# A fused two-block transformer kernel on eight cores: another order of steps, the wfc split on the vector engine, the wproj split partly later

## The chip, the cores and the metric

The kernel runs on all 8 cores of one Trainium2 chip. Each core works on one sequence of 256 tokens, with the same weights, and the cores exchange nothing. The metric is the device time of the slowest core in microseconds; lower is better.

## What is computed

Four residual sub-layers on `x` of 256 x 256 (tokens x features), each on a layer norm of the running value:

```python
x = x + L0_attn_a(_layernorm(x), ...)   # a block of its own: attention with 16 query heads, one key/value head, then a GELU MLP
x = x + L0_ffn(_layernorm(x), ...)      # silu(x @ gate8 * gs) * (x @ up8 * us) @ down8 * ds, I = 768
x = x + L0_attn_b(_layernorm(x), ...)   # one head of width 256
x = x + L0_ffn(_layernorm(x), ...)      # the same weights again

# inside L0_attn_a
h = _ln(x, ln1_g, ln1_b)
q = (h @ wq + bq).reshape(B, S, 16, 16); kv = h @ wkv + bkv
scores = einsum('bshd,btd->bhst', q, k) * scale, causal; probs = softmax(scores)
x = einsum('bhst,btd->bshd', probs, v) @ wo + bo + res
h = gelu(_ln(x, ln2_g, ln2_b) @ wfc + bfc)        # 256 -> 1024
return h @ wproj + bproj + x

# inside L0_ffn: the weights go through 8 bits
wq = w.astype(float8_e4m3fn).astype(x.dtype)
```

All inputs are 32-bit floats.

## The kernel before

Everything stays in SBUF; the 8 PSUM banks are handed out by the table `BANK`. The order of the work on every engine comes from one list, `ORDER`: each engine walks it and does its part of each step, so a step's place in the list is its place in each engine's queue. A name is step.instance, and a third field gives the parts done there.

The steps the text speaks of, in order: `bn1, var1, ln1` statistics and normalised `hn`; `tr1` transposes, with the affine part into `in_full`, `in_hi`, `in_lo`; `k`, `q` projections; `selk`, `selq` copies of keys and queries into stacks `kst`, `qst` for the heads; `vp` transposes of V; `sm` scores whose row maxima DVE takes; `mt` transposes of the maxima, copied (negated) into `qst`; `st` transposed scores with the exponential on ScalarE into `probs`; `pv` probabilities times V; `raw`, `ta`, `nrm`, `ts` bring the result into `ao_hi`, `ao_lo`; `wo`; layer norm 2 and `tr2`; `fc` and `proj` with GELU between; `res2` the sum into `cur[2]`; layer norm 3; `gu` (gate and up), `down`, `sc3`, `res3`; layer norm 4, `g`, `cq`, `vw`, `sb`, `pt`, `out` for the second attention; layer norm 5, `gv`, `dv`, `sc5`, `res5`. `tw`, `mqk`, `wvo` prepare products of the second attention's weights; `warm.n` are matmuls of zeros.

A 32-bit product is made of two parts: each operand is split into a rounded `_hi` and a rest `_lo`, and TensorE multiplies hi by hi, hi by lo and lo by hi. Weights are split beside the main work, in chunks:

- `ACT_PREP` names what ScalarE splits and behind which step. For `wo`, `wfc`, `wproj` (`SHIFTED_LO`) it writes `_hi` and a negated copy into `_lo`, and GpSimd then issues a transfer that adds the raw weight to `_lo` (accumulating DMA, line 435).
- `DVE_PREP` names the four stages of the 8-bit rounding of `gate`, `up`, `down`, two chunks each of 128 x 768: `m` (mask of the exponent, L665), `g` (the grid, L670), `s` (subtract, L674), then GpSimd's accumulating DMA `b` (`POOL_PREP`, L446), then `c` (L678). `gate` and `down` share the tile `grid`, so `down.m` waits for `gate.b`.
- GpSimd issues these transfers in the order of `POOL_PREP`, all into one software queue. SyncE issues all loads of weights at the start.

TensorE's `proj` begins with `need("wproj")`, which waits for both halves of `wproj_lo`; `gu` needs both chunks of `gate` and `up`, `down` both chunks of `down`.

Of the kernel before, what the change touches and what calls it, by code (L numbers as in the profile page):

```python
# [57 lines left out]
    wo.0 bn2.0 wo.1 var2.0 bn2.1 var2.1 ln2.0 ln2.1 mqk.0 warm.4 tr2.0 wvo.0.0 tr2.1 wvo.0.1 warm.5
    fc.0 proj.0 warm.6 res2.0 bn3.0 var3.0 res2.1 bn3.1 ln3.0 var3.1 ln3.1 tr3.0 wvo.0.2 tr3.1 warm.7
    gu.0 down.0 sc3.0 res3.0 sc3.1 bn4.0 res3.1 var4.0 bn4.1 var4.1 ln4.0 ln4.1 warm.8 tr4.0 warm.9 tr4.1 cq.0  # L60
    g.0 cq.1 vw.0 sb.0 sb.1 vw.1 warm.10 pt.0 pt.1 out.0 bn5.0 out.1 var5.0 bn5.1 var5.1 ln5.0 ln5.1 warm.11 tr5.0 warm.12
# [7 lines left out]
WARM = [(0, 10), (2, 4), (5, 3), (0, 3), (0, 3), (0, 1), (0, 5), (0, 3), (7, 11),  # L69
        (5, 1), (6, 1), (7, 11), (5, 1), (0, 3)]  # L70
# [39 lines left out]
def build(nc, x, columns, rows, wq, wkv, wo, wfc, wproj, w_qk_t, w_v, w_out_t, gate_w, up_w, down_w, out):  # L110
    ctx = ExitStack()
    with ctx:  # L112
# [197 lines left out]
        NEXT_TABLE = {("st", 2): ACT.Gelu_apprx_tanh, ("proj", 0): ACT.Silu, ("down", 0): ACT.Exp, ("out", 0): ACT.Silu}  # L310

        def last_read(step, i, r):
# [74 lines left out]
        def _(sp):  # L387
# [6 lines left out]
            for i in range(HALVES):  # L394
                sp.dma_start(x_in[:, i, :], x[0, tokens(i), :]).then_inc(x_loaded[i], 16)
# [904 lines left out]
```

## Time and profile before

| | before |
|---|---|
| time, median of 3 runs | 103.63 us (103.62 to 104.34) |
| the profiled execution's own time | 102.5 us |
| its span on the slowest core, core 1 | 100.8 us (the cores: 98.0 to 100.8) |
| TensorE busy | 88.3 us, 88% |
| VectorE busy | 72.6 us, 72% |
| ScalarE busy | 58.2 us, 58% |
| GpSimd busy | 31.9 us, 32% |
| DMA, software queue (GpSimd) | 4.72 MB, 24.4% of 16 engines |
| DMA, hardware queue (SyncE) | 7.15 MB, 23.8% |

The warm-up matmuls of zeros (17.7 us) count as TensorE's work, so its 88% says little of what it could save. Transfers are busy in the first 60% of the span and absent behind it. The stages of core 1, read from the timeline: to the first row maximum 15.8 us, to the first `nrm` 31.6, to `fc` 43.2, to `res2` 54.6, to `gu` 61.8, to `sc3` 71.5, to `gv` 88.7, to the end 100.8.

### The profile page before, as it was taken

The numbers are of one execution on the slowest core, as the hardware profiler recorded it, in microseconds if no ns is written. First come the engines' busy times: TensorE is split into PE (matmuls) and PEld (weight loads), VectorE is DVE, ScalarE is ACT, GpSimd is POOL, SyncE is SP. The second block draws the span as 40 slices with busy tenths as digits, with TensorE's granted clock in tenths as the row PEclk, the third lists the DMA queues.
The fourth block names the chain that finished last, engine by engine and source line by source line (L and its number), as shares of the span: only waits on it lengthen the run. The fifth ranks groups of instructions, "written<-read, shape, count | busy, mean of one in ns | idle before, by whom it ended". The sixth has DMA issues, their size and how long they took to land. (4 is left out here: it accounts for less than half of the span.)

```text
span 100.8 us, 1735 instructions; the slowest of 8 cores (98.0 to 100.8 us)
## 1 busy us (share of the span) xinstructions
PE 88.3 (88%) x574; PEld 67.7 (67%) x574; DVE 72.6 (72%) x186; ACT 58.2 (58%) x123; POOL 31.9 (32%) x55
## 2 busy tenths in 40 slices
PE   5929998998699698999599999999989989999960
PEld 2215886765235466789499597999728957489950
DVE  5577537999998568499997854388674788738861
ACT  5245395789798999849960012468513357148700
POOL 6349820427662466156310250000043400400000
PEclk9995899999999999999999998599999999999998
DMA  4699999999849699953992008000000000000003
GB/s 65 136 304 235 318 334 272 349 302 262 254 89 184 133 200 204 211 98 76 196 191 56 0 10 156 0 0 0 0 0 0 7 0 0 3 0 0 7 0 104
DMA packets 6729, 11.98 MB, mean 119 GB/s; under 512 B 832, under 2 KB 4160, under 8 KB 6720
## 3 DMA queue, kind: packets, MB, share of 16 engines
q0 software_dynamic: 1584, 4.72, 24.4%
q1 hardware_dynamic: 5136, 7.15, 23.8%
q8 instruction: 5, 0.08, 0.3%
q14 instruction: 4, 0.03, 0.1%
HBM read 6.88 MB, written 0.26 MB: 71 GB/s over the span
## 5 line engine op out<-in xcount | busy, mean ns | idle before, releaser
L950 PE MATMUL bank<-zeros_b 128*128 128x512 bf16 x60 | 17.7, 427 | 2.1 <-DVE zeros_b L680 1.1
L455 POOL TENSOR_TENSOR rstd<-veps,neg_half 128x1 f32<-128x1 f32 x10 | 6.0, 617 | 30.1 <-DVE veps L716 30.1
L950 PEld LDWEIGHTS bank<-zeros_b 128*128 128x128 bf16 x60 | 6.0, 106 | 8.4 <-issue 2.6
L554 ACT ACTIVATE in_hi<-bank 128x256 fp32r<-128x256 f32 x6 | 2.3, 384 | 15.5 <-PE bank L972 15.5
L844 DVE SCALAR_TENSOR_TENSOR wfc_raw<-bank,columns,wproj_raw 128x256 f32<-128x256 f32 x12 | 5.8, 483 | 4.5 <-ACT wproj_raw L629 2.8
L629 ACT ACTIVATE wproj_raw<-bank,columns 128x256 f32<-128x256 f32 x12 | 5.7, 475 | 5.2 <-PE bank L897 4.9
L796 DVE TENSOR_REDUCE m<-bank 128x2 f32<-128x512 f32 (+1 forms) x12 | 7.5, 683 | 1.1 <-PE bank L1034 1.0
L586 ACT ACTIVATE probs<-bank 128x512 f32<-128x512 f32 x12 | 6.5, 599 | 1.1 <-PE bank L1060 0.9
L1060 PE MATMUL bank<-qst,kst 128*128 128x512 f32 x12 | 4.7, 459 | 1.4 <-DVE qst L776 1.0
L972 PE MATMUL bank<-ident,hn 128*128 128x128 f32 x16 | 3.4, 297 | 2.9 <-DVE hn L721 2.9
L496 POOL TENSOR_SCALAR_AFFINE_SELECT probs<-probs 128x512 f32<-128x512 f32 x6 | 4.4, 752 | 3.9 <-ACT probs L586 3.9
L972 PEld LDWEIGHTS bank<-ident,hn 128*128 128x128 f32 x16 | 1.7, 146 | 5.8 <-DVE hn L721 3.4
L897 PE MATMUL bank<-in_hi,gate_8bit 128*128 128x256 f32 x24 | 5.4, 309 | 0.0
L897 PE MATMUL bank<-in_lo,gate_8bit 128*128 128x256 f32 x24 | 5.4, 310 | 0.0
L897 PE MATMUL bank<-down_8bit,mid_hi 128*128 128x256 f32 x24 | 5.3, 280 | 0.0
L633 ACT ACTIVATE mid_hi<-wfc_raw 128x256 fp32r<-128x256 f32 x12 | 4.9, 411 | 0.6 <-DVE wfc_raw L844 0.6
L897 PE MATMUL bank<-down_8bit,qst 128*128 128x256 f32 x24 | 5.2, 279 | 0.0
L897 PE MATMUL bank<-wproj_hi,mid_hi 128*128 128x256 f32 x16 | 4.1, 286 | 1.2 <-DMA wproj_lo<-wproj_raw 1.2
L849 DVE TENSOR_TENSOR qst<-wfc_raw,mid_hi 128x256 fp32r<-128x256 f32 x12 | 5.0, 417 | 0.3 <-ACT mid_hi L633 0.3
L897 PE MATMUL bank<-in_lo,up_8bit 128*128 128x256 f32 x24 | 5.2, 302 | 0.0
L623 ACT ACT_TABLE_LOAD x4 | 5.1, 1283 | 0.1
L897 PE MATMUL bank<-in_hi,up_8bit 128*128 128x256 f32 x24 | 5.1, 298 | 0.0
(220 smaller groups left out, 267.3 us busy)
## 6 DMA issues: line engine op xcount, KB each, us to landing
wfc_raw<-in_wfc SPq DMA_DIRECT2D x1, 1024.0 KB, 12.6
wproj_raw<-in_wproj SPq DMA_DIRECT2D x1, 1024.0 KB, 15.9
wfc_lo<-wfc_raw POOLq DMA_DIRECT2D x2, 512.0 KB, 4.8
wproj_lo<-wproj_raw POOLq DMA_DIRECT2D x2, 512.0 KB, 5.6
gate_raw<-in_gate_w SPq DMA_DIRECT2D x1, 768.0 KB, 9.0
up_raw<-in_up_w SPq DMA_DIRECT2D x1, 768.0 KB, 13.9
down_raw<-in_down_w SPq DMA_DIRECT2D x1, 768.0 KB, 17.2
gate_raw<-grid POOLq DMA_DIRECT2D x2, 384.0 KB, 4.4
```

The costliest lines, as they stand in the source:

```text
L455: pool.tensor_tensor(rstd[:, i, c:c + 1], veps[:, i, c:c + 1], neg_half[:, :], ALU.pow)\
L586: act.activation(probs[i][:, r, :], bank(step, i, r)[:, :], ACT.Exp, scale=HD ** -0.5)\
L623: act.activation(scratch[:, :], ident[:, 0:1], NEXT_TABLE[key])
L629: act.activation(silu[:, S * t:S * t + S], bank(step, i, 2 * t)[:, 0:S], ACT.Silu, scale=col["gate_scale"][:, t:t + 1]).then_inc(silu_ok, 1)
L633: act.activation(mid_hi[:, t - 1, :], full[:, S * t - S:S * t], ACT.Copy).then_inc(fuse_hi, 1)
L796: dve.reduce_max(dst, src, axis=AX_X).then_inc(max_ok[i], 1)
L844: dve.scalar_tensor_tensor(out=full[:, f], in0=bank(step, i, 2 * t + 1)[:, 0:S], scalar=col["up_scale"][:, t:t + 1], in1=silu[:, f], op0=A ...
L849: dve.tensor_tensor(mid_lo[:, t - 1, :], full[:, S * t - S:S * t], mid_hi[:, t - 1, :].bitcast(F32), ALU.subtract).then_inc(fuse_lo, 1)
L897: ins = pe.matmul(o, sta, mov, start=(first and n == 0), stop=(last and n == len(products) - 1))
L950: pe.matmul(bank(step, i)[:, :], zeros_b[:, :], zeros_b[:, :].unsqueeze(1).broadcast_to([P, 4, P]), start=True, stop=True)
L972: ins = pe.transpose(bank(step, i)[:, P * k:P * k + P], src[:, P * k:P * k + P], ident[:, :])
L1060: ins = pe.matmul(b[:, :], keys, qst[:, 4 * g:4 * g + 4, tokens(min(i, 1))], start=True, stop=not masked)
```

## The change

The list `ORDER` and the tables beside it are rewritten, and some operations go to other engines:

- The two loads of x are one; `columns` is loaded before `wq`. DVE copies its selection matrices partly ahead of x and partly behind `ln1`. The affine part of the first half of `tr1` goes to DVE, `wq_lo` from GpSimd to DVE, `y` from DVE to GpSimd, `v_t` and the first of four `qst` copies from ScalarE to DVE.
- `k` is finished before `q` begins.
- Maxima of the two halves alternate, `pv.0` comes between parts of `st.2`, and nothing stands between the last maximum and `mt.2`'s copy on DVE.
- `wfc` is split whole on DVE (`h`, `l`), behind `mt.2` and `raw.0`; ScalarE and GpSimd have no part in it. ScalarE splits `wproj` 0 to 2 at the same place as before and 3 behind the first GELU chunk. `gate`'s and `up`'s rounding moves from the stretch of the exponentials to `fc`.
- `tw` moves behind `wo.1`, its two copies on ScalarE into `wvo`; `mqk` moves behind `proj` into bank 4, which `proj` used; the small bias products of `wvo` are in two parts, one behind `down`.
- `proj` waits for each half of `wproj_lo` apart. `down` and `dv` finish their first half of tokens earlier. Fewer matmuls of zeros.

```diff
-    sm.0.01 selq.0.3 sm.0.23 sm.1 mt.0 sm.2.01 st.0.01 sm.2.2 st.0.2 mt.1 sm.2.3 st.0.3 st.1.01 mt.2 st.1.23 st.2
-    pv.0 raw.0 pv.1 pv.2 ta.0 raw.1 ta.1 tw.0 warm.2 nrm.0 nrm.1 ts.0 ts.1 warm.3
+    sm.0.01 selq.0.3 sm.0.2 sm.1.0 sm.0.3 sm.1.123 mt.0 sm.2.0 st.0.01 sm.2.1 mt.1 sm.2.2 st.0.2 sm.2.3 st.0.3
+    st.1.0 mt.2 st.1.123 st.2.0 pv.0 st.2.123 raw.0 pv.1 pv.2 ta.0 raw.1 ta.1 nrm.0 nrm.1 ts.0 warm.10 ts.1
...
+ACT_PREP = {"start": ["wkv0"], "tr1.1": ["wq0"], "sm.1": ["wo0"], "ts.1": ["wproj0", "wproj1", "wproj2"],
+            "fc.0.0": ["wproj3"]}
...
-            for i in range(HALVES):
-                sp.dma_start(x_in[:, i, :], x[0, tokens(i), :]).then_inc(x_loaded[i], 16)
+            sp.dma_start(x_in[:, :, :], tiles(x[0, :, :])).then_inc(x_loaded, 16)
             load("wkv", raw["wkv"][:, :, :], tiles(wkv))
+            load("columns", col_table[:, :], columns)
             load("wq", raw["wq"][:, :, :], tiles(wq))
-            load("columns", col_table[:, :], columns)
...
+                if name == "wfc":
+                    whole, hi, lo = (chunk(t, n, CHUNKS[name]) for t in (raw[name], *w[name]))
+                    if stage == "h":
+                        dve.wait_ge(loaded[name], 16)
+                        dve.tensor_copy(hi, whole).then_inc(w_hi_ok[name], 1)
+                    else:
+                        dve.wait_ge(w_hi_ok[name], n + 1)
+                        dve.tensor_tensor(lo, whole, hi.bitcast(F32), ALU.subtract).then_inc(ready[name], 1)
+                    return
...
-                    need("wproj")
-
                     def whole(j, c):
+                        pe.wait_ge(lo_landed["wproj"][c // 2], 16)
                         pe.wait_ge(gelu_hi, c + 1)
...
-                    for t in range(MT_FF - 2):
-                        for j in range(HALVES):
-                            product(j, t, mid_hi, fuse_hi)
+                    for j in range(HALVES):
+                        for t in range(MT_FF + 1):
+                            if t < MT_FF and (j == 0 or t > 1):
+                                product(j, t, mid_hi, fuse_hi)
                             if t > 0:
-                                product(j, t - 1, mid_lo, fuse_lo)
```

VectorE, from the split `down_raw` work behind the last GELU rest to the sum `res2.0` (L813 before), as it stood. `qst<-wfc_raw` is the rest of the GELU output, `up_8bit` the last stage of a chunk of `up`:

```order
L835 TENSOR_TENSOR qst<-wfc_raw,mid_hi 128x512 [waits gelu_hi] x4
L678 TENSOR_SCALAR up_8bit<-up_raw 128x768 [waits rounded8_up_1]
L665 TENSOR_SCALAR grid<-down_raw 128x768 [waits rounded8_gate_1,loaded_down]
L670 TENSOR_SCALAR grid<-grid 128x768 [waits binade8_down]
L813 TENSOR_TENSOR gate_raw<-bank,base 128x256 [waits base2_ok_0,pe_done_0]
```

The same place now, from the last rest of the GELU output to the same sum (L855 now):

```order
L882 TENSOR_TENSOR qst<-wfc_raw,mid_hi 128x512 [waits gelu_hi]
L696 TENSOR_SCALAR probs<-up_raw 128x768 [waits loaded_up]
L701 TENSOR_SCALAR probs<-probs 128x768 [waits binade8_up]
L705 TENSOR_TENSOR up_raw<-up_raw,probs 128x768 [waits grid8_up]
L709 TENSOR_SCALAR gate_8bit<-gate_raw 128x768 [waits rounded8_gate_0]
L709 TENSOR_SCALAR gate_8bit<-gate_raw 128x768 [waits rounded8_gate_1]
L709 TENSOR_SCALAR up_8bit<-up_raw 128x768 [waits rounded8_up_0]
L696 TENSOR_SCALAR grid<-down_raw 128x768 [waits rounded8_gate_0,loaded_down]
L701 TENSOR_SCALAR grid<-grid 128x768 [waits binade8_down]
L705 TENSOR_TENSOR down_raw<-down_raw,grid 128x768 [waits grid8_down]
L696 TENSOR_SCALAR grid<-down_raw 128x768 [waits rounded8_gate_1,loaded_down]
L855 TENSOR_TENSOR gate_raw<-bank,base 128x256 [waits base2_ok_0,pe_done_0]
```

Ten operations now stand between the last GELU rest and the sum, where three stood; one waits for the first accumulating transfer of `up`.

GpSimd, behind its six selections on `probs` to the statistics of layer norm 3: the piece of the difference (- before, + now; lines without a sign are in both). `wproj_lo`, `gate_raw`, `up_raw`, `down_raw` are accumulating transfers.

```order
+L455 TENSOR_TENSOR rstd<-veps,neg_half 128x1 x2
+L435 DMA wproj_lo<-wproj_raw 128x1024
+L482 TENSOR_TENSOR base<-base,wo_raw 128x256 x2
 L446 DMA gate_raw<-grid 128x768 x2
-L435 DMA wfc_lo<-wfc_raw 128x1024 x2
-L446 DMA up_raw<-probs 128x768
 L435 DMA wproj_lo<-wproj_raw 128x1024
-L455 TENSOR_TENSOR rstd<-veps,neg_half 128x1 x2
-L478 TENSOR_TENSOR base<-base,wo_raw 128x256 x2
-L435 DMA wproj_lo<-wproj_raw 128x1024
```

Both transfers of `gate` now stand behind the sums into `base` in `fc`, and the second half of `wproj_lo` behind them.

VectorE in `gu`, the last operations before `sc3` (L905 now): `wfc_raw` is the product of gate and up, `qst` its rest, `down_8bit` the last chunk of `down`.

```order
L893 SCALAR_TENSOR_TENSOR wfc_raw<-bank,columns,wproj_raw 128x256 [waits silu_ok,pe_done_0]
L898 TENSOR_TENSOR qst<-wfc_raw,mid_hi 128x256 [waits fuse_hi]
L709 TENSOR_SCALAR down_8bit<-down_raw 128x768 [waits rounded8_down_1]
L898 TENSOR_TENSOR qst<-wfc_raw,mid_hi 128x256 [waits fuse_hi]
L905 TENSOR_TENSOR base<-bank,rows 128x256 [waits pe_done_0]
```

Before, the second `down_8bit` stood behind the third of the six products; now it stands behind the sixth.

## Rows read from the trace of the kernel before

**Rows 1.** Cores view: span and mean granted clock of the slowest core.

```profile
core 1: 100.8 us, clock 0.961
```

**Rows 2.** Timeline of core 1: start us, duration us, engine, line, operation, output<-input, count [idle before].

```profile
4.97 0.43 DVE L705 BATCH_NORM_STATS2 bnst<-x_in 128x6 f32<-128x256 f32 x1 [0.72 <-DMA x_in<-in_x]
...
14.01 1.56 ACT L574 ACTIVATE qst<-bank 96x512 fp32r<-96x512 f32 x3
...
15.76 2.10 DVE L796 TENSOR_REDUCE m<-bank 128x4 f32<-128x512 f32 x3 [0.54 <-PE bank L1034]
```

**Rows 3.** Tile view of x_in, core 1: issue to landing of the two loads.

```profile
DMA to landing us min/median/max: 2.0/2.9/3.7
```

**Rows 4.** Timeline of core 1, last maximum to first normalisation of the heads.

```profile
25.80 0.70 DVE L776 TENSOR_SCALAR qst<-bank 32x512 fp32r<-32x512 f32 x1
...
28.21 2.81 PE L1078 MATMUL bank<-probs,vaug 128*32 128x512 f32 x24
...
31.64 0.26 DVE L802 RECIPROCAL rden<-bank 128x16 f32<-128x16 f32 x1 [0.34 <-PE bank L1086]
```

**Rows 5.** Timeline of core 1, from there to the sum behind wo.

```profile
32.26 1.04 PE L1129 MATMUL bank<-ident,wqkb_raw 128*128 128x128 f32 x8
...
35.69 0.66 ACT L554 ACTIVATE ao_hi<-bank 128x256 fp32r<-128x256 f32 x2
...
37.72 0.42 DVE L813 TENSOR_TENSOR wo_raw<-bank,base 128x256 f32<-128x256 f32 x1
```

**Rows 6.** Timeline of core 1, fc and proj.

```profile
43.02 0.76 DVE L735 TENSOR_TENSOR in_lo<-in_full,in_hi 128x256 fp32r<-128x256 f32 x2
...
43.15 0.36 PE L897 MATMUL bank<-in_hi,wfc_hi 128*128 128x256 f32 x1
...
47.46 0.55 DVE L665 TENSOR_SCALAR grid<-down_raw 128x768 int32<-128x768 int32 x1
...
48.64 0.96 DVE L674 TENSOR_TENSOR down_raw<-down_raw,grid 128x768 f32<-128x768 f32 x1
...
49.52 0.68 DVE L818 TENSOR_TENSOR wvo_lo<-bank,wvo_hi 128x512 fp32r<-128x512 f32 x1
...
50.12 2.49 DVE L835 TENSOR_TENSOR qst<-wfc_raw,mid_hi 128x512 fp32r<-128x512 f32 x4
...
50.30 0.35 PE L897 MATMUL bank<-wproj_hi,mid_hi 128*128 128x256 f32 x1 [1.24 <-DMA wproj_lo<-wproj_raw]
...
54.60 0.42 DVE L813 TENSOR_TENSOR gate_raw<-bank,base 128x256 f32<-128x256 f32 x1 [0.46 <-PE bank L897]
```

**Rows 7.** Timeline of core 1, two issues of accumulating transfers by GpSimd.

```profile
35.67 1.20 POOL L446 DMA_DIRECT2D up_raw<-probs  x1
...
38.72 0.85 POOL L435 DMA_DIRECT2D wproj_lo<-wproj_raw  x1 [1.85 <-ACT wproj_lo L513]
```

**Rows 8.** Tile view of up_raw, core 1: its three transfers, the first load the longest.

```profile
DMA to landing us min/median/max: 4.9/6.5/13.9
```

**Rows 9.** Tile view of wproj_lo, core 1: its two transfers.

```profile
DMA to landing us min/median/max: 4.5/5.6/6.6
```

**Rows 10.** Tile view of down_raw, core 1: its three transfers.

```profile
DMA to landing us min/median/max: 3.8/4.3/17.2
```

**Rows 11.** Timeline of core 1, layer norm 3 to sc3.

```profile
58.66 1.84 PE L897 MATMUL bank<-columns,wqk 128*128 128x1 f32 x16
...
61.79 0.48 PE L897 MATMUL bank<-in_hi,gate_8bit 128*128 128x256 f32 x2
...
69.77 0.41 DVE L849 TENSOR_TENSOR qst<-wfc_raw,mid_hi 128x256 fp32r<-128x256 f32 x1
...
71.49 0.42 DVE L856 TENSOR_TENSOR base<-bank,rows 128x256 f32<-128x256 f32 x1 [0.73 <-PE bank L897]
```

**Rows 12.** Windows view, TensorE of core 1: window, length, busy (count), granted clock, DMA, GB/s.

```profile
62.00:64.00 2.00, 2.00 (x12) 0.56 0.26 48
```

**Rows 13.** Chain that ended last, core 1: the gate and up products of gv.

```profile
88.78 8.07 PE bank L897 x67
```

More of the change, by code:

```diff
@@ L54 @@
     bn1.0 bn1.1 var1.0 var1.1 ln1.0 ln1.1 warm.0 tr1.0 tr1.1 warm.1
-    k.0 q.0 selk.0 selq.0.012 vp.0
-    sm.0.01 selq.0.3 sm.0.23 sm.1 mt.0 sm.2.01 st.0.01 sm.2.2 st.0.2 mt.1 sm.2.3 st.0.3 st.1.01 mt.2 st.1.23 st.2
-    pv.0 raw.0 pv.1 pv.2 ta.0 raw.1 ta.1 tw.0 warm.2 nrm.0 nrm.1 ts.0 ts.1 warm.3
[L58 to L61, printed above, removed]
+    k.0 q.0 selk.0 vp.0 selq.0.012
+    sm.0.01 selq.0.3 sm.0.2 sm.1.0 sm.0.3 sm.1.123 mt.0 sm.2.0 st.0.01 sm.2.1 mt.1 sm.2.2 st.0.2 sm.2.3 st.0.3
+    st.1.0 mt.2 st.1.123 st.2.0 pv.0 st.2.123 raw.0 pv.1 pv.2 ta.0 raw.1 ta.1 nrm.0 nrm.1 ts.0 warm.10 ts.1
+    wo.0 bn2.0 var2.0 wo.1 tw.0 bn2.1 var2.1 ln2.0 ln2.1 warm.2 tr2.0 wvo.0.0 tr2.1 wvo.0.1 warm.4
+    fc.0 proj.0 warm.5 mqk.0 res2.0 bn3.0 var3.0 res2.1 bn3.1 ln3.0 var3.1 ln3.1 tr3.0 wvo.0.3 tr3.1 warm.7
+    gu.0 down.0 sc3.0 res3.0 bn4.0 sc3.1 res3.1 var4.0 bn4.1 var4.1 ln4.0 ln4.1 wvo.0.2 warm.8 tr4.0 warm.9 tr4.1 vw.0
+    g.0 cq.0 cq.1 sb.0 sb.1 vw.1 pt.0 pt.1 out.0 bn5.0 out.1 var5.0 bn5.1 var5.1 ln5.0 ln5.1 warm.11 tr5.0 warm.12
     tr5.1 warm.13
@@ L308, in build @@
         FFN = {"gu": 0, "gv": MT_FF}
-        NEXT_TABLE = {("st", 2): ACT.Gelu_apprx_tanh, ("proj", 0): ACT.Silu, ("down", 0): ACT.Exp, ("out", 0): ACT.Silu}
+        NEXT_TABLE = {("raw", 1): ACT.Gelu_apprx_tanh, ("proj", 0): ACT.Silu, ("down", 0): ACT.Exp, ("out", 0): ACT.Silu}
         def last_read(step, i, r):
@@ L427, in _, with prepare @@
             pool.memset(flat(vaug), 1.0).then_inc(m_clear, 1)
[L429 to L430 removed]
+            def prepare(work):
+                name, n = work[:-1], int(work[-1])
                 if name in SHIFTED_LO:
@@ L525, in _ @@
                 key = (step, i)
-                if step in AFFINE:
-                    if step == "tr1":
-                        act.wait_ge(loaded["columns"], 16)
+                if key == ("tr1", 1):
+                    act.wait_ge(loaded["columns"], 16)
+                    for k in range(KT):
+                        act.wait_ge(*done(key, k))
+                        act.activation(in_full[:, k, tokens(i)], norm_tile(step, i, k), ACT.Identity,
+                                       scale=col["ln1_g"][:, k:k + 1], bias=col["ln1_b"][:, k:k + 1]).then_inc(affine[i], 1)
+                    act.wait_ge(affine[i], KT)
+                    act.activation(in_hi[:, :, tokens(i)], in_full[:, :, tokens(i)], ACT.Copy).then_inc(affine_hi[i], 1)
+                if step == "tr2":
                     for k in range(KT)[i:]:
@@ L564, in _ @@
                                        bias=col["bq"][:, j:j + 1]).then_inc(q_hi_ok, 1)
-                    act.activation(v_t[VT, :], bank("k", 0)[VT, 0:S], ACT.Identity, bias=col["bkv"][VT, :])\
-                        .then_inc(vt_ok, 1)
                 if step == "selk":
@@ L571, in _ @@
                 if step == "selq":
-                    for r in parts or range(4):
+                    for r in [r for r in parts if r > 0]:
                         act.wait_ge(*done(key, r))
@@ L767, in _ @@
                         .then_inc(k_lo_ok, 1)
+                    dve.tensor_scalar(v_t[VT, :], bank("k", 0)[VT, 0:S], col["bkv"][VT, :], None, ALU.add)\
+                        .then_inc(vt_ok, 1)
                 if step == "q":
@@ L773, in _ @@
                                                  op0=ALU.add, op1=ALU.subtract).then_inc(q_lo_ok, 1)
+                if key == ("selq", 0) and 0 in parts:
+                    dve.wait_ge(*done(key, 0))
+                    dve.tensor_copy(qst[0:STACK, 0:2, :], blocks(bank(step, i, 0)[0:STACK, :], 2)).then_inc(qst_first, 1)
                 if step == "mt" and i == 2:
```

212 lines of the change are left out of this document (124 added, 88 removed), and 6 rows, old and new, of tables (BANK, DVE_PREP).

## The prediction

> **What bounds the kernel now.** I read the cores view first: the slowest core spans 100.8 us at a mean clock of 0.961 [rows 1]. Then the timeline of that core, looking at each stage for what ends the wait at its front; the chain view covers only the last quarter and is one unbroken alternation of TensorE and VectorE there, so it says little of the first three quarters, where the change is.
>
> To the first row maximum at 15.76 the chain is the landing of x (DVE idles 0.72 until 4.97), layer norm 1, k and q, and ScalarE's copies of about 0.52 each [rows 2]. From there VectorE sets the pace: twelve maxima, and behind them three operations on `gate_raw` before the copy at 25.80 that the last scores need. The exponentials end in a dense block of `pv` products (2.81 us) and the first reciprocal stands at 31.64 [rows 4]. Then ScalarE is the bound: the `ts` transposes begin behind `tw` (1.04 from 32.26) and the zeros behind it, at about 33.8, but ScalarE copies `ao_hi` only at 35.69, since it works off `wfc` and `wqk`. The sum behind `wo` stands at 37.72 [rows 5]. `fc` begins at 43.15, `proj` at 50.30 behind a wait of 1.24 on the second half of `wproj_lo`, and `res2.0` at 54.60, VectorE having idled only 0.46: in this stretch VectorE is nearly full [rows 6]. `gu` begins at 61.79, held by small bias products in TensorE's queue (16 in 1.84 us), and `sc3` stands at 71.49 [rows 11].
>
> **Part by part.** The sum is made against the profiled execution, span 100.8 and own time 102.5; its median is 103.63, 1.1 more, and I carry the difference in the span over to the median. All stage times are of core 1.
>
> To the first maximum. `v_t` and one of four `qst` copies leave ScalarE: two times 0.52 [rows 2], of which VectorE gets one copy back on the path, so about 0.5 is won. The single load of x: before, one half landed 2.0 after its issue and the other 3.7 [rows 3]; the whole can hardly land before the first nor much after the second. Both statistics now follow it, so the end is a loss of 0.3 if it lands at 4.97 as now, and a gain of 0.8 if early. `wq_lo` on DVE and `y` on GpSimd lie beside the products of k. I take -1.0 in all, between +0.2 and -1.5.
>
> First maximum to `fc`. (1) Without the three `gate_raw` operations the copy at 25.80 comes about 1.1 earlier, at the last maximum plus 0.8. ScalarE's queue of exponentials then is the limit, 0.5 earlier than before. `pv.0`, a third of the 2.81 us of products [rows 4], runs between exponentials instead of behind them. Together -1.0 for the reciprocal at 31.64 (ends -0.5 and -1.5). The `wfc` split is four times a cast and a subtraction of 128x512: the subtraction costs 0.62 (four in 2.49), the cast between two thirds of the 0.55 of a 128x768 operation and all of it [rows 6], so 4.0 to 4.7. It has some 5.4 us between that copy and the reciprocal, less 0.7 for the `att_raw` copy: hidden, or late by at most 0.4, which I take as zero. Had it no cover it would cost its whole 4 us. (2) `tw` and three matmuls of zeros no longer stand before `ts`: -1.35. (3) `ao_hi` waited 1.9 on ScalarE, now 0.4: -1.5. ScalarE's three chunks of `wproj` behind it take 3.1 and just end before `tr2` needs it. (4) the two `gate_8bit` operations ahead of the sum: -0.5. The rest up to `fc` is the same chain (5.43 from 37.72 to 43.15). Sum -4.35.
>
> `fc` to `res2.0`: here it is paid back. Before: 54.60 - 43.15 = 11.45, 0.46 of it idle [rows 6]. VectorE starts this stretch with `in_lo` and then loses `mqk_lo`, one `up_8bit` and one grid operation (1.7), and gains two masks and three grids (0.59 each by 47.46 to 48.64, which is one of each), three subtractions (0.88 by 48.64 to 49.52) and two `gate_8bit` (0.5): 2.95 + 2.65 + 1.0 = 6.6. That makes 11.0 - 1.7 + 6.6 = 15.9 if nothing waits. All ten operations behind the last GELU rest stand ahead of `res2.0`, and the seventh waits for `up`'s first accumulating transfer. GpSimd issues `gate`'s second transfer when its subtraction is done, 5.85 behind `fc`'s start (in_lo 0.6, then 0.59 + 0.88 + 0.59 + 0.59 + 0.6 + 0.62 + 0.88, and 0.5 that I allow for the operations that run beside GpSimd's sums, an estimate), then the second half of `wproj_lo`, then, at 9.2, `up`'s. A lone transfer of 384 KB lands 3.8 after its issue, one of 512 KB 4.5 [rows 9, 10]: 0.7 for 128 KB, so 2.1 and 2.8 of draining each when they queue. The other bound is `wproj_lo`'s first half, which landed at 38.72 + 6.6 = 45.3 behind `up`'s at 35.67 + 6.5 = 42.2: 3.1 for 512 KB [rows 7 to 9]. So `gate` lands at 9.65, `wproj_lo` at 12.45, `up` at 14.55 (15.1 by the other bound); then 0.5, 0.59, 0.59, 0.88, 0.59, and `res2.0` starts at 17.7 (15.9 to 18.3): +6.25. TensorE stops in `proj` at about 8.2, as the chunks of the second half need `wproj_lo`, and goes on at 12.45; at the pace of now (34 products from 50.30 to 54.45, 0.12 each [rows 6]) the 28 left end at 15.9, before the sum has run. At half the clock they would end at 18.4, still beside the second sum. What is late is VectorE, not TensorE.
>
> `res2.0` to `gu`: before 7.19 [rows 6, 11], because 20 small products stood before the last transpose. Now 8 of them do, and `mqk`'s eight larger ones, which cannot start before the sum as they take its bank, fit before the first transpose. The chain of sum, statistics, second `hn` (4.6), transpose and copy (1.1) gives 5.7: -1.5 (ends -1.7, and -0.7 if `mqk` comes at the low clock).
>
> `gu` to `sc3`: TensorE needs both `down_8bit`. The last now follows the rest at 69.77 [rows 11]: it ends near 70.7, 14 products of 0.12 follow, `sc3` stands at about 72.6 instead of 71.49. With `mqk_lo` and a `down_raw` subtraction ahead of the products: +1.2 (0.8 to 1.7). To `tr4`: bias products and 3 zeros in place of 11 zeros, and the second half of `down` ends later behind the first: +0.4. `g` to `dv`: other order, same work: 0. `dv`: four more products behind the end of the first half, so VectorE's last four operations start 0.35 earlier: -0.35.
>
> Sum: -1.0 - 4.35 + 6.25 - 1.5 + 1.2 + 0.4 - 0.35 = +0.65. Span 101.45, median 104.3.
>
> **Rivals.** *The debt is not called in.* If the accumulating transfers overlap and `up`'s first has landed when VectorE gets to it, `res2.0` stands at 15.9 and 1.8 is saved: 102.5. For it: nothing shows the software queue deeper than two transfers. Against it: up and wproj_lo landed 3.1 apart although issued 3.05 apart, and the second took 6.6 instead of 4.5 [rows 8, 9].
>
> *The clock holds in `gu`.* On core 1 the granted clock is 0.56 at 62 to 64 [rows 12], mostly the 1.2 GHz level, behind the small bias products. `gu` to `sc3` takes 9.70 there [rows 11] against 8.07 for the same products in `gv` [rows 13], about 1.5. If `mqk`, dense and now just ahead, keeps the clock up: 102.8. Against it: the longer silence of TensorE in `proj`.
>
> *The clock falls where it held.* TensorE now stands still from 8.2 to 12.45 in `proj` and again until the sum frees `mqk`'s bank. If it then runs at 1.2 GHz through `mqk` and `tr3`, or again behind the bias products now put before `tr4`, one more spell lies on the path: 1.5 by the same pair of rows, 105.8. It decides only if the low spell reaches past `res2.0`, since before that VectorE is later. For it: core 1 lost the clock at a lesser silence [rows 12]. Against: only a part of the 9.7 us stretch was low.
>
> By the Trainium skill, "TensorE: Matmul & The Clock Gate", section on HAM oscillation, a TensorE that waits for a transfer between two groups of products is throttled again and begins the next group cold. That speaks against this change; by it the last rival is the likeliest case, at 105.8. The fall in rows 12 follows small products and not a wait, so the trace bears it out only in part.
>
> **Chances.** Forecast as summed 0.44 (103.2 to 105.4); debt not called in 0.16; clock holds 0.14; clock falls 0.22; something else 0.04. A measurement of this kernel can tell about 1% from no change, 102.6 to 104.7. Faster: 0.10 and 0.07 from the two faster cases, whose times lie about that edge, 0.07 from the forecast's lower side with an early x, 0.03 from the rest: 0.27. Slower: 0.20 from the falling clock, 0.14 from the forecast's upper side, 0.01: 0.35. Same: 0.38. The range takes in both faster cases less 0.8 for an early x, and the falling clock with the slower draining: 101.7 to 106.2.
>
> **What would show it.** In the profile after: the first maximum 1 earlier; `fc`'s first product near 37.8; TensorE in `proj` idle for some 4 us until `wproj_lo`; VectorE waiting about 1.6 for `up`'s transfer and going straight from `down_raw` into `res2.0` near 55.5; `gu` near 61.2; `down` starting behind the last `down_8bit`. Wrong if `fc` starts later than 40 (the split was not hidden), if VectorE waits for TensorE at `res2.0` (then the debt is smaller), or if a low clock lies elsewhere than in `gu`.

## The result and the profile after

The changed kernel takes 105.19 us (median of 4, 104.81 to 105.24) against 103.62 (median of 4) for the kernel before: ratio 1.020, 95% interval 1.015 to 1.025. So it is slower, by 1.5 to 2.5%. The ratio is taken over the runs in which no half of the chip was slowed down, so it is not just the quotient of the two medians. The forecast was 104.3, which is 0.65 or 0.6% above the kernel before. The profiled execution spans 103.1 on its slowest core, where the one before had 100.8 [rows 1].

Cores view of the changed kernel: span and mean granted clock.
```profile
core 3: 103.1 us, clock 0.950
```
Timeline of core 3 up to the sum behind `wo`; these rows answer to [rows 2, 4, 5].
```profile
4.27 0.75 DVE L736 BATCH_NORM_STATS2 bnst<-x_in 128x6 f32<-128x256 f32 x2 [0.62 <-DMA x_in<-in_x]
...
14.24 5.69 DVE L838 TENSOR_REDUCE m<-bank 128x4 f32<-128x512 f32 x9 [0.96 <-PE bank L1084]
...
23.41 0.70 DVE L818 TENSOR_SCALAR qst<-bank 32x512 fp32r<-32x512 f32 x1 [0.75 <-PE bank L1093]
...
24.14 0.43 DVE L685 CAST wfc_hi<-wfc_raw 128x512 fp32r<-128x512 f32 x1
...
29.26 0.69 DVE L688 TENSOR_TENSOR wfc_lo<-wfc_raw,wfc_hi 128x512 fp32r<-128x512 f32 x1
...
29.87 0.25 DVE L844 RECIPROCAL rden<-bank 128x16 f32<-128x16 f32 x1
```
The first maximum stands at 14.24 (15.76 before). The `wfc` split fills VectorE from 24.14 until the reciprocal, without a gap before it: the split, not TensorE, releases the reciprocal.

Timeline of core 3, `fc` to `gu`; answers to [rows 6, 7, 11].
```profile
38.05 0.36 PE L941 MATMUL bank<-in_hi,wfc_hi 128*128 128x256 f32 x1
...
44.54 0.90 POOL L446 DMA_DIRECT2D gate_raw<-grid  x1 [2.28 <-DVE gate_raw L705]
...
45.42 0.89 POOL L435 DMA_DIRECT2D wproj_lo<-wproj_raw  x1
...
51.16 0.58 PE L941 MATMUL bank<-wproj_hi,mid_hi 128*128 128x256 f32 x1 [4.81 <-DMA wproj_lo<-wproj_raw]
...
53.17 0.56 DVE L709 TENSOR_SCALAR up_8bit<-up_raw 128x768 fp32r<-128x768 f32 x1 [2.20 <-DMA up_raw<-probs]
...
55.71 0.55 DVE L696 TENSOR_SCALAR grid<-down_raw 128x768 int32<-128x768 int32 x1
...
56.18 0.42 DVE L855 TENSOR_TENSOR gate_raw<-bank,base 128x256 f32<-128x256 f32 x1
...
57.84 0.42 DVE L855 TENSOR_TENSOR gate_raw<-bank,base 128x256 f32<-128x256 f32 x1
...
61.45 0.48 PE L941 MATMUL bank<-in_hi,gate_8bit 128*128 128x256 f32 x2
...
68.85 0.50 PE L941 MATMUL bank<-down_8bit,mid_hi 128*128 128x256 f32 x2 [1.48 <-DVE down_8bit L709]
```
Both waits that were forecast are there: TensorE 4.81 for `wproj_lo`, VectorE 2.20 for `up`'s transfer, and the first sum (56.18) follows directly on the last operation into `grid` (55.71). `down` starts behind the last `down_8bit`. `proj`, taken up again at 51.16 at half clock, ends at 57.4 on this core, so the eight products of `mqk` begin behind the first sum and TensorE does not stand still ahead of them.

Timeline of core 3, the stretch of `g`, and windows of its TensorE there (window, length, busy and count, granted clock, DMA, GB/s).
```profile
78.18 0.40 PE L941 MATMUL bank<-in_lo,mqk_hi 128*128 128x256 f32 x2
...
79.12 0.48 DVE L783 SCALAR_TENSOR_TENSOR mid_hi<-bank,shift,mid_hi 128x256 fp32r<-128x256 f32 x1 [0.16 <-ACT mid_hi L557]
...
79.53 0.27 DVE L877 TENSOR_SCALAR cq<-bank,shift 128x1 f32<-128x1 f32 x1
...
79.94 0.35 PE L941 MATMUL bank<-z_parts,in_hi 128*128 128x2 f32 x2 [1.02 <-DVE cq L877]
```
```profile
52.00:54.00 2.00, 2.00 (x11) 0.50 1.03 190
...
78.00:80.00 2.00, 0.97 (x10) 1.00 0.00 0
80.00:82.00 2.00, 2.00 (x14) 0.75 0.04 8
82.00:84.00 2.00, 2.00 (x11) 0.50 0.02 4
```
This was in no step of the prediction. `cq.1` now stands directly behind `cq.0` in the same bank, so TensorE waits until VectorE has read `cq.0`, which VectorE does only behind the two rests of `g`. Then the clock falls to its 1.2 GHz level (0.50) through the scores and `vw.1`. Five of the eight cores fell there (2, 3, 4, 6 and 7); on the other three the stretch from the exponential to `out` is 3.15 instead of 3.8.

The account, stage by stage, in us. Each column compares a core of the kernel before with one of the changed kernel. Those of the last column, core 4 before (mean clock 1.00) and core 5 after, lost no clock ahead of `fc`, in `gu` or in `g`.

| stage | predicted | core 1 before, core 3 after | core 4 before, core 5 after |
|---|---|---|---|
| start to first maximum | -1.0 | 15.76 to 14.24 | 14.56 to 13.75 |
| to `fc` | -4.35 | 27.39 to 23.81 | 27.38 to 23.80 |
| to `res2.0` | +6.25 | 11.45 to 18.13 | 11.44 to 18.10 |
| to `gu` | -1.5 | 7.19 to 5.27 | 7.19 to 5.27 |
| to `sc3` | +1.2 | 9.70 to 9.35 | 8.17 to 9.36 |
| to `gv` | +0.4 | 17.21 to 20.06 | 17.22 to 19.23 |
| to the last sum | -0.35 | 9.42 to 9.56 | 9.43 to 9.57 |
| sum | +0.65 | +2.3 | +3.7 |

The kernel before was itself slow by clock: core 1 [rows 12] and four more of its eight cores show the low level somewhere from 58 to 66. Its core 4, without it, ended its last sum at 95.39, core 1 at 98.12.

### The profile page after: what moved, and what is told of

It is laid out like the page before. It is cut to its first block, busy times and chain, and to the rows that moved or that the text cites. A ratio compares the mean times of both kernels' runs of the same rounds, so it can differ in the third digit from the quotient of the medians.

```text
span 103.1 us, 1707 instructions; the slowest of 8 cores (101.8 to 103.1 us)
## 1 busy us (share of the span) xinstructions
PE 86.6 (84%) x556; PEld 67.8 (66%) x556; DVE 78.1 (76%) x196; ACT 53.1 (52%) x113; POOL 32.1 (31%) x54
## 4 chain that ended last, share of the span: by engine, by line
PE 47%; DVE 32%; DMA 9%; issue 5%; ACT 3%; POOL 2%; POOLq 1%; DVEq 0%
PE bank L941 32%; DMA up_raw<-probs 5%; DMA x_in<-in_x 3%; DVE wfc_lo L688 3%; PE bank L1019 3%; PE bank L997 3%; DVE bnst L736 2%; PE bank L1093 2%; DVE gate_raw L705 2%; DVE grid L701 2%; DVE grid L696 2%; DVE hn L752 2%; DVE wfc_hi L685 2%; PE bank L1084 2%; DVE qst L882 2%
## 5 line engine op out<-in xcount | busy, mean ns | idle before, releaser
L997 PE MATMUL bank<-zeros_b 128*128 128x512 bf16 x42 | 13.2, 439 | 1.0 <-DVE zeros_b L711 1.0
L941 PE MATMUL bank<-wproj_hi,mid_hi 128*128 128x256 f32 x16 | 5.5, 359 | 4.8 <-DMA wproj_lo<-wproj_raw 4.8
L997 PEld LDWEIGHTS bank<-zeros_b 128*128 128x128 bf16 x42 | 4.4, 111 | 5.1 <-issue 2.2
L941 PEld LDWEIGHTS bank<-wproj_hi,mid_hi 128*128 128x128 f32 x16 | 4.1, 258 | 5.0 <-DMA wproj_lo<-wproj_raw 5.0
L606 ACT ACTIVATE mqk_hi<-bank 128x512 fp32r<-128x512 f32 x1 | 0.6, 597 | 11.3 <-PE bank L941 11.3
L941 PEld LDWEIGHTS bank<-down_8bit,mid_hi 128*128 128x128 f32 x24 | 4.3, 188 | 1.9 <-DVE down_8bit L709 1.7
L941 PE MATMUL bank<-wproj_lo,mid_hi 128*128 128x256 f32 x16 | 5.3, 349 | 0.0
L941 PE MATMUL bank<-in_hi,gate_8bit 128*128 128x256 f32 x24 | 4.9, 288 | 0.0
## 6 DMA issues: line engine op xcount, KB each, us to landing
wfc_raw<-in_wfc SPq DMA_DIRECT2D x1, 1024.0 KB, 15.1
down_raw<-in_down_w SPq DMA_DIRECT2D x1, 768.0 KB, 18.1
```

The costliest lines, as they stand in the source:

```text
L941: ins = pe.matmul(o, sta, mov, start=(first and n == 0), stop=(last and n == len(products) - 1))
L997: pe.matmul(bank(step, i)[:, :], zeros_b[:, :], zeros_b[:, :].unsqueeze(1).broadcast_to([P, 4, P]), start=True, stop=True)
```

## Experiments

Every kernel below was timed beside the kernel before on the same chip. What is compared is its ratio to that one, which is 1.020 for the changed kernel; the interval behind a ratio is the 95% interval. Cores differ in when they reach the first maximum, so times of two kernels are compared behind a common point, as a rule behind `fc`'s first product.

**A bank of its own for cq.1.**
```diff
-("cq", 0): 6, ("cq", 1): 6,
+("cq", 0): 6, ("cq", 1): 4,
```


> The changed kernel with one bank number altered: the second pair of cq products gets bank 4 (free since down) instead of bank 6, which the first cq still holds. Theory (the g stage is late because cq.1, now directly behind cq.0, waits until VectorE has read cq.0, and TensorE loses its clock over this silence): TensorE's wait of 1.02 before the second cq products is gone, the scores behind it start about 1.0 earlier, and the clock stays up through the scores and vw.1; the stretch from sc3 to the first product of gv falls from 20.06 to 18.5 or less, and the span from 103.1 to about 101.6. Rival (VectorE sets the pace there, since cq.0 and cq.1 stand behind the two rests of g in its queue and the first score maximum needs them all): the wait only moves behind the scores, sc3 to gv stays at 19.7 or more, span 102.7 or more. Second rival (the fall of the clock follows from something else, as the bias products before tr4): 1.0 is won and the clock still falls, span 102.1.

Measured: 103.19, ratio 1.008 (1.005 to 1.012), slowest span 101.7. Timeline of its core 3 (to compare with 78.18 and 79.94 above):
```profile
78.44 0.40 PE L941 MATMUL bank<-in_lo,mqk_hi 128*128 128x256 f32 x2
78.67 0.28 PE L941 MATMUL bank<-z_parts,in_hi 128*128 128x2 f32 x2
...
79.50 0.36 PE L941 MATMUL bank<-in_hi,mid_hi 128*128 128x256 f32 x1
```
The wait is gone, no core is below 1.00 from 74 to 86, and `sc3` to `gv` is 18.1 on every core (20.06 and 19.23). One number gives back 1.2% of the 2.0%. Both halves of the theory hold: 1.1 by the wait alone (19.23 to 18.1), 0.8 more by the clock on the cores that lost it. Against before (17.2), 0.9 is left in this stretch. The timelines of core 4 before and core 3 here place it: 0.25 more from `sc3` to the second transpose of layer norm 4, 0.4 from there to the first scores, 0.4 from the scores to `out`, and 0.15 less behind that. No experiment takes these apart.

**The second half of `wproj_lo` issued earlier.** GpSimd holds it behind `gate`'s second transfer, which waits for VectorE's subtraction (2.28 in the rows above).
```diff
-"fc.0": ["gate.b0", "gate.b1", "wproj1", "up.b0", ...
+"fc.0": ["gate.b0", "wproj1", "gate.b1", "up.b0", ...
```


> The changed kernel with GpSimd issuing the second half of wproj_lo between gate's two accumulating transfers and not behind both. Nothing else moves. Theory (VectorE's debt and its wait of 2.20 for up's transfer set res2.0, TensorE's wait in proj lies beside it): TensorE's wait in proj falls from 4.81 to about 1.3 (transfer issued at 42.4, landed near 47.5), but the four transfers behind each other land at most 1.2 earlier, so VectorE's wait for up falls from 2.20 to 1.0 at most and res2.0 comes from 56.18 to 55.0 at the earliest; the kernel gains 0 to 1.2. Rival (TensorE's wait for wproj_lo and its low clock in proj are what delays res2): the 3.5 that TensorE wins come through, res2.0 near 53, span near 100.5.

Measured: 105.89, ratio 1.037 (1.031 to 1.044): slower than the changed kernel, which neither theory had. Timeline and windows of its slowest core, 0:
```profile
47.48 0.39 PE L941 MATMUL bank<-wproj_hi,mid_hi 128*128 128x256 f32 x1 [1.59 <-DMA wproj_lo<-wproj_raw]
...
55.11 3.78 PE L941 MATMUL bank<-wqk 128*128 128x256 f32 x8 [3.83 <-DVE gate_raw L855]
```
```profile
52.00:54.00 2.00, 0.00 (x0) 0.82 0.66 123
54.00:56.00 2.00, 0.89 (x2) 0.50 0.02 5
```
Up to the sum the theory was right: TensorE's wait fell by 3.2, VectorE's for `up` from 2.20 to 1.10, and the sum stands 17.03 behind `fc` instead of 18.13. But TensorE, done with `proj` at 51, now stood still for 3.83 until the sum freed `mqk`'s bank, and took up `mqk` at half clock: its eight products took 3.78 (1.89 in the changed kernel). They stand directly ahead of the transposes of layer norm 3. In the changed kernel the standstill lay in `proj` and the slow group beside VectorE's work; here it lies on the path. All eight cores fell (0.50 somewhere from 53 to 63).

**The waiting cast later in VectorE's queue.**
```diff
-"gate.c1", "up.c0", "down.m0", "down.g0", "down.s0", "down.m1"]
+"gate.c1", "down.m0", "down.g0", "down.s0", "up.c0", "down.m1"]
```


> The changed kernel with one operation moved in VectorE's queue: the up_8bit that waits for up's first accumulating transfer stands behind the three operations on down's first chunk instead of ahead of them. No work is added or removed. Theory (only VectorE is late): the wait of 2.20 is covered by 2.1 of work, res2.0 from 56.18 to 54.3, the second sum at 55.9, gu 1.9 earlier, span near 101.2. Rival (TensorE, which resumed proj at 51.16 at half its clock and ended it at 57.4, is nearly as late): the first sum comes at about 54.7, but the second waits for TensorE and stands at 57.4 instead of 57.84, gu 0.4 earlier, span near 102.7.

Measured: 104.24, ratio 1.0175 (1.012 to 1.023), the rival's result. Timeline of its core 3:
```profile
54.05 0.42 DVE L855 TENSOR_TENSOR gate_raw<-bank,base 128x256 f32<-128x256 f32 x1 [0.29 <-PE bank L941]
...
56.99 0.42 DVE L855 TENSOR_TENSOR gate_raw<-bank,base 128x256 f32<-128x256 f32 x1 [1.18 <-PE bank L941]
```
VectorE is 1.6 earlier at the first sum (16.52 behind `fc` instead of 18.13), and then waits 1.18 for TensorE at the second, since `proj` ran at half clock from 50.7 on. `gu` gains 0.15 to 1.0, depending on how soon a core's clock came back. The gain in the median is inside the intervals.

**Both together.**

> The changed kernel with both edits: the second half of wproj_lo issued between gate's two transfers, and the waiting up_8bit behind the three operations on down's first chunk. Theory that two queues are late at about the same point (VectorE by up's transfer, TensorE by wproj_lo's): neither edit alone gives what both give; res2.0 at 54.1, the second sum at 55.8, gu about 2 earlier, span near 101.0. If VectorE alone is late this kernel equals the one with only the up_8bit moved; if TensorE alone is late it equals the one with only the transfers reordered.

Measured: 103.67, ratio 1.016 (1.009 to 1.023). The first sum stands at 53.45 and the second at 55.12, without a wait, and the spans tell the rest. Timeline of core 2, then the cores view (the other five cores have 99.3 to 100.0):
```profile
53.93 1.99 PE L941 MATMUL bank<-wqk 128*128 128x256 f32 x8 [2.65 <-DVE gate_raw L855]
```
```profile
core 3: 99.6 us, clock 1.000
core 4: 101.7 us, clock 0.966
...
core 7: 100.2 us, clock 0.983
```
So two queues were late, as thought: neither edit alone gives what both give, and on every core the second sum stands 2.3 earlier behind `fc` than in the changed kernel (17.5, not 19.8). The measured time hardly moves, as it is the slowest core's: TensorE stands still 2.6 before `mqk` on all cores, and cores 4 and 7 lost the clock behind it (`mqk` takes 2.78 and 3.66 there).

**Zeros in that standstill, without and with the bank.** Both kernels have the two reorderings. The edit shown is that of the zeros; the second kernel has the edit of `cq.1`'s bank as well.
```diff
-5: (0, 1), 7:
+5: (0, 10), 7:
```


> The kernel with both reorderings and ten matmuls of zeros behind proj instead of one; cq.1 still shares its bank with cq.0. It tells the zeros apart from the bank. Theory: no core falls to the low clock from 54 to 66, the slowest core gains about 2 over the kernel with the reorderings alone (span 101.7 down to 99.7), the undisturbed ones nothing. Rival: the zeros only take time, the spread of the cores stays 2 us and the median does not move.

> The kernel with both reorderings (second half of wproj_lo between gate's transfers, the waiting up_8bit behind down's first three operations), with the second cq in a bank of its own, and with ten matmuls of zeros behind proj instead of one: they run in the 2.6 that TensorE stands still until the first sum frees mqk's bank. Theory (the low clock in mqk, tr3 and gu follows that silence and is worth 2 us on the core that it hits; the bank is worth 1.2 on every core): all cores hold the clock at 1.00 from 54 to 66, all spans within 0.6 of each other near 98.4, median 2% below the kernel before. Rival (the low clock comes whatever TensorE does in that gap, or the zeros hold mqk up): some core again at 0.50 in that stretch, spans of 100 or more on it, median within 1% of the kernel before.

Measured: zeros alone 102.27, ratio 0.999 (0.996 to 1.002); zeros and bank 101.20, ratio 0.987 (0.985 to 0.990), faster than the kernel before. Timeline of core 1 with zeros and bank; its cores view; the cores view with zeros alone:
```profile
50.68 2.33 PE L997 MATMUL bank<-zeros_b 128*128 128x512 bf16 x10
...
53.63 1.99 PE L941 MATMUL bank<-wqk 128*128 128x256 f32 x8 [0.61 <-DVE gate_raw L855]
```
```profile
core 0: 99.5 us, clock 0.999
```
```profile
core 3: 99.8 us, clock 0.979
...
core 5: 101.3 us, clock 0.983
```
With zeros and bank the other seven cores span 98.1 to 98.5. `mqk` starts 0.47 behind the first sum, as it did without the zeros, and takes 1.99: the zeros cost nothing and no core falls there in either kernel. With zeros alone the slowest core is 5, which lost its clock before the first maximum, and cores 0 and 3 fell in `g`, where the bank is still shared. With the bank, too, no window of any core from 6 to 94 is below 1.00.

**The last subtraction on `down_raw` earlier, first in the wrong place.** Both kernels are the one with zeros and bank, and move `down_8bit`'s last cast from the sixth tile to the fifth.
The first:
```diff
-"ln3.1": ["up.c1"], "tr3.1": ["down.s1"], "gu.0.2": ["down.c0"], "gu.0.5": ["down.c1"]
+"var3.1": ["down.s1"], "ln3.1": ["up.c1"], "gu.0.2": ["down.c0"], "gu.0.4": ["down.c1"]
```
The second, against the first:
```diff
-"var3.1": ["down.s1"], "ln3.1": ["up.c1"],
+"var3.1": ["up.c1"], "ln3.1": ["down.s1"],
```


> As the kernel with reorderings, own bank and ten zeros, and the last subtraction on down_raw moved from behind mqk_lo to VectorE's wait for the second variance of layer norm 3, its last cast from the sixth tile of gu to the fifth. Theory (down starts late because its last accumulating transfer is issued in gu and the cast stands near the end of VectorE's queue): TensorE's wait of 1.48 before down falls to 0.5 or less, hn of the second half comes 0.3 later since the wait there is 0.66 and the subtraction 0.95, net gain 0.7 to 1.1 over that kernel, span near 97.5. Rival (down waits for the last rest of the products anyway): gain under 0.3, or a loss of 0.3.

> The kernel with all fixes (both reorderings, cq bank, ten zeros), with the second up_8bit in VectorE's wait for the second variance (0.55 in a wait of 0.66), the last subtraction on down_raw directly behind the second hn and the last cast of down at the fifth tile of gu. Theory (the earlier subtraction was right and only its place wrong: 0.95 did not fit ahead of hn, made TensorE stand still before tr3.1 and cost the clock): hn stays where it is (57.1 on an undisturbed core), gu at 58.4 to 58.8, TensorE's wait before down gone, down 0.9 earlier, all cores at clock 1.00 from 56 to 64, span near 97.5, median 0.9 below that kernel. Rival (in_lo, 0.4 later, moves gu as much as hn did, or up's second transfer has not landed at 56.5): gu 0.4 to 0.8 later and a net gain under 0.4.

Measured: first 101.51, ratio 0.991 (0.988 to 0.994); second 100.61, ratio 0.979 (0.974 to 0.985). Timeline and windows of core 0 of the first:
```profile
56.64 0.95 DVE L705 TENSOR_TENSOR down_raw<-down_raw,grid 128x768 f32<-128x768 f32 x1
...
56.80 1.19 POOL L455 TENSOR_TENSOR rstd<-veps,neg_half 128x1 f32<-128x1 f32 x1 [1.04 <-DVE veps L747]
...
58.03 0.41 DVE L752 TENSOR_SCALAR hn<-gate_raw,mv,rstd 128x256 f32<-128x256 f32 x1 [0.44 <-POOL rstd L455]
...
58.50 0.44 PE L1019 MATMUL bank<-ident,hn 128*128 128x128 f32 x2 [0.77 <-DVE hn L752]
```
```profile
58.00:60.00 2.00, 1.50 (x7) 0.80 0.27 53
60.00:62.00 2.00, 2.00 (x12) 0.50 0.80 156
```
`hn` came 0.65 later, twice the 0.3 expected. I had counted on GpSimd's power (0.55 in the kernel with the two reorderings) to run beside the subtraction; beside it it takes 1.19, and VectorE waits 0.44 more. TensorE's wait for `hn` is 0.77, and six of eight cores lost the clock. Core 1, one of the two that did not, gained 0.3; the median lost 0.4%, within the intervals. The second kernel, timeline of core 1:
```profile
56.62 0.55 DVE L709 TENSOR_SCALAR up_8bit<-up_raw 128x768 fp32r<-128x768 f32 x1
...
57.62 0.41 DVE L752 TENSOR_SCALAR hn<-gate_raw,mv,rstd 128x256 f32<-128x256 f32 x1 [0.44 <-POOL rstd L455]
...
65.80 0.51 PE L941 MATMUL bank<-down_8bit,mid_hi 128*128 128x256 f32 x2 [0.64 <-DVE down_8bit L709]
```
`gu` is 0.24 later behind the sum, `down` 0.7 earlier behind `gu`, no core falls from 56 to 64, and the gain over the kernel with zeros and bank is 0.8%. TensorE still waits 0.64 for the last `down_8bit`, so the expected 0.9 was half got. This kernel is the best: 2.1% faster than the kernel before (1.5 to 2.6%), and by the two ratios 4% faster than the changed one.

**A quarter of the `wfc` split later.**
```diff
-"raw.0": ["wfc.h2", "wfc.l2", "wfc.h3", "wfc.l3"],
+"raw.0": ["wfc.h2", "wfc.l2"], "ts.1": ["wfc.h3", "wfc.l3"],
```


> The changed kernel with the last quarter of the wfc split moved from ahead of the first reciprocal to behind the split of ao. Theory (the split was not wholly hidden: the last subtraction ends as the reciprocal starts, while the transposes that it waits for are ready): the reciprocal comes 0.4 to 0.7 earlier than at 15.63 behind the first maximum, fc 0.4 to 0.7 earlier as well, since the moved 1.1 lies in the waits of VectorE for ScalarE and TensorE, or directly ahead of the sum behind wo, where it would cost up to 0.6 again. The end of the kernel is helped by less than 0.3, as the transfers pace res2. Rival (TensorE's transposes set the reciprocal): no earlier than now by more than 0.1.

Measured: 106.57, ratio 1.039 (1.035 to 1.043). Timeline of core 3:
```profile
28.82 0.26 DVE L844 RECIPROCAL rden<-bank 128x16 f32<-128x16 f32 x1 [0.69 <-PE bank L1136]
...
35.66 0.55 PE L1019 MATMUL bank<-ident,hn 128*128 128x128 f32 x2 [2.09 <-DVE hn L752]
```
The reciprocal came 0.3 earlier (15.3 behind the first maximum instead of 15.63) and now waits for TensorE, so the split had cost just 0.3. Moved, it lies whole on the path: the sum behind `wo` is 2.45 behind `ao_hi` instead of 1.5, TensorE stands 2.09 before layer norm 2's transposes (1.14 in the changed kernel), and five cores lose the clock in this stretch. The hope that the 1.1 would lie in waits was wrong.

**The split back on ScalarE and transfers, in the new order.** `wfc` is split by ScalarE and two accumulating transfers, and the rounding of `gate` and `up` begins in attention, as before the change; cq bank and ten zeros are kept.
```diff
-ACT_PREP = {... "sm.1": ["wo0"], ...
+ACT_PREP = {... "sm.1": ["wo0", "wfc0"], "raw.1": ["wfc1", "wfc2", "wfc3"], ...
-"mt.2": ["wfc.h0", "wfc.l0", "wfc.h1", "wfc.l1"],
+"sm.2": ["gate.m0", "gate.m1", "gate.g0"], "mt.2": ["gate.s0", "gate.g1", "gate.s1"],
```


> The new order with the cq bank and the ten zeros, but the preparation of the weights as before the change: ScalarE and accumulating transfers split wfc, and VectorE's grid operations on gate stand in attention again. It tells the moved split apart from the new order. Theory (what the split on VectorE saves ahead of fc comes back as debt ahead of res2): fc near 40.5 instead of 37.4, since the score copy waits 1.1 for three gate operations, ao_hi 1.5 for ScalarE's wfc copies, and the sum 0.5 for two gate casts; fc to the first sum in 11.5 instead of 15.8; the sum at 52.0, about 1 ahead of the 53.15 of the kernel with every fix, and the span near 97.4. Rival (the split on VectorE pays once its transfers are put in order): the first sum at 53.5 or later, span 98.5 or more.

Measured: 104.36, ratio 1.011 (1.001 to 1.020), against 0.987 for the kernel that splits on VectorE. Timeline of its core 4:
```profile
24.90 0.47 PE L1113 MATMUL bank<-qst,kst 128*128 128x512 f32 x1 [1.44 <-DVE qst L820]
...
35.34 0.36 PE L943 MATMUL bank<-wo_hi,ao_hi 128*128 128x256 f32 x1 [3.02 <-ACT ao_hi L567]
...
53.59 0.56 DVE L711 TENSOR_SCALAR up_8bit<-up_raw 128x768 fp32r<-128x768 f32 x1 [1.87 <-DMA up_raw<-probs]
```
`fc` starts at 42.49, not 40.5, and `res2.0` at 55.13, where the split on VectorE has 53.16: the rival. Without the split on VectorE TensorE waits 1.44 for the score copy and 3.02 for `ao_hi`, and all eight cores lose the clock between 34 and 42. So the split on VectorE, with the later rounding that goes with it, is worth about 2 us at `res2` once the queues behind it are in order; how much of this is the lost clock was not measured apart. My theory that the debt eats it was true of the order as changed, not of the split.

**The bias products of the kernel before, moved alone.**
```diff
-fc.0 proj.0 warm.6 res2.0 ... ln3.1 tr3.0 wvo.0.2 tr3.1 warm.7
+fc.0 proj.0 wvo.0.2 res2.0 ... ln3.1 tr3.0 tr3.1 warm.7
```


> The kernel before with one move: its bias products (24, of them 20 of one column) stand directly behind proj in place of five matmuls of zeros, and no longer between the two transposes of layer norm 3. It does by itself what the change does for the stretch from res2 to gu. Theory (in that stretch TensorE's queue is what is late, by the bias products; one-column products leave the clock to fall as a standstill does): gu comes about 1.4 earlier relative to res2.0 (7.19 to about 5.8), the chain of sum, statistics, hn and transpose being next; the low clock is then found on several cores from 57 on, earlier than at 60 to 66 as now, and takes back part of it; span 99.5 to 100.8 and median 0 to 1.3% below the kernel before. Rival (the clock falls because of a wait and not of the small products): no core falls between 56 and 66, all spans below 98.5, and the median 2% or more below.

Measured: 101.77, ratio 0.992 (0.987 to 0.997). `res2.0` to `gu` is 6.13 on its core 0 instead of 7.19: the move is worth 1.06, and the cores that keep the clock span 96.6, shorter than any core of any other kernel here. Windows of core 7, one of four cores (3, 5, 6, 7) that lost it from 58 to 64:
```profile
58.00:60.00 2.00, 2.00 (x21) 1.00 0.00 0
60.00:62.00 2.00, 1.75 (x8) 0.66 0.25 49
62.00:64.00 2.00, 2.00 (x10) 0.50 0.79 152
```
TensorE counts as 100% busy ahead of the fall. Before it were one-column products, one short wait and three zeros. The fall comes, but whether the small products alone bring it is not settled, as transposes with waits stand between. Moving the bias products and then holding the clock was not tried.

## Why the prediction was right or wrong

The forecast leaned to a small loss and put its largest cost in the right place, ahead of `res2`. The median came out 0.9 above it, but the loss itself was mis-sized: 0.65 of span was forecast, and the slowest core of the profile took 2.3 more. That difference is what is left of two larger misses of opposite sign, in `g` (2.45 too little) and in the clock of `gu` (1.55 too much), so that the median fell near the forecast is partly luck.

- To the first maximum, -1.0: right in the main. -0.8 from core 4 to core 5, and the same between the medians of the eight cores (14.8 and 14.0). Core 1 lost 0.7 more; its clock was low there (0.70 at 6 to 10), but core 5 of the same run stands at 15.61 with a granted clock of 1.00, so that the clock is the reason is not shown.
- First maximum to the reciprocal, -1.0: mis-sized, it was -0.25. The early `pv.0` gave about 0.55, as thought. The exponentials gained nothing: the last ends 13.5 behind the first maximum in both kernels. The split, which I took as hidden, cost 0.3: in its second quarter, beside GpSimd's selections, the cast takes 0.86 instead of 0.43.
- Reciprocal to `fc`, -3.35: right, -3.33.
- `fc` to `res2.0`, +6.25: right in mechanism and nearly in size, +6.7. The chain of GpSimd's issues, the queued transfers and the operations behind `up`'s came as worked out; GpSimd issued `gate`'s second transfer 6.5 behind `fc` (44.54) and not 5.85, and nearly all of that 0.6 was passed on to `up`'s landing (15.1, not 14.55) and to the sum. So the debt was called in, and the rival that it is not failed. "What is late is VectorE, not TensorE" holds for the first sum only. `proj` at half clock ended near 57.4 (19.35 behind `fc`, where the text had 18.4), directly ahead of the second sum: with VectorE relieved, TensorE became the limit at once.
- `res2.0` to `gu`, -1.5: -1.9. The kernel before with that move alone gives -1.06.
- `gu` to `sc3`, +1.2: right at full clock (+1.19 from core 4 to 5). But the low clock of core 1, which I kept, was gone: the rival "the clock holds in `gu`" came true on every core and gave back 1.5 there.
- "`g` to `dv`: other order, same work: 0" is the step that failed. With what stands before `tr4`, priced at +0.4, the stretch took +2.85 on core 3. I had read the order as the same work and not looked at which bank each step takes and who must read it first. 1.1 is the wait that this makes and 0.8 the clock behind it, both shown by `cq.1`'s own bank. Of the other 0.9, 0.25 lies before `tr4` and 0.6 behind it, by the order, with the cause open.
- `dv`, -0.35: wrong, +0.1.

The rival "the clock falls where it held" came true, in `g` and not at `res2`. Its price was 0.8, not 1.5. The prediction named a low clock elsewhere than in `gu` as a sign that it is wrong, and by that sign it was. In the changed kernel every core is at 0.50 behind the 4.81 in `proj`, where it costs the first sum nothing. The Trainium skill's page "TensorE: Matmul & The Clock Gate", section on HAM oscillation, has it that a group of products behind a wait for a transfer begins cold. The runs agree for the wait of 4.81 (all eight cores fell), and not for the 1.57 to 1.66 that is left of it with the two reorderings, behind which no core fell in `proj`. The slow group cost time only where it was moved onto the path.

In the kernels whose two `cq` share a bank, between none and six of the eight cores fell in `g`; in those with a bank of its own, none. The same page's section "A second HAM failure mode: psum-queue depth-cycling" tells of bf16 products of 512 columns that change banks each round and stand still briefly so often that the clock swings. Here one wait of 1.02 in 32-bit products is enough on some cores, so the trace agrees only in that short standstills at a bank can cost the clock.

## What to carry over

Price a reordering by the order of reads on each bank as well as by the work: two steps that share a bank may stand next to each other only if the first is read at once. When one queue is late, look at how late the next one is before counting on the gain: here TensorE took back 0.6 to 1.45 of the 1.6 that VectorE had won. A standstill of TensorE that a reordering leaves ahead of work on the path can cost more than the reordering wins; here ten matmuls of zeros in it cost nothing and held the clock.

## What was not expected of the hardware

- The time of eight cores follows the clock of the unluckiest one: with the same code cores spanned 99.3 and 101.7, and the kernel with both reorderings moved from 1.020 to 1.016 where the second sum came 2.3 earlier on every core.
- VectorE and GpSimd slow each other: a 128x512 cast on VectorE takes 0.43 alone and 0.86 beside GpSimd's selections, the subtraction 0.69 and 1.00; GpSimd's power on 128x1 takes 0.55 alone, 0.79 beside a cast of 0.55 and 1.19 beside a subtraction of 0.95. A wait of VectorE for GpSimd is thus no free place for work of VectorE.
- Accumulating transfers that are issued closely drain one behind the other: in the changed kernel `wproj_lo`, issued at 45.42, landed at about 51.1, and `up`, issued at 47.67, at about 53.2, 2.0 apart. That is 5.5 for the 384 KB of `up`, where a lone one takes 3.8 [rows 10].
